# The running counts of rows per expert added by VectorE instead of GpSimd

### What does this kernel compute?

```python
x = x + xattn(ctx, ctx, layernorm(x))            # x: 32 x 256 x 256
...
scores = softmax(einsum('bsd,ed->bse', x, Wg))   # 8 experts
rw, sel = top_k(scores, 2)
routing_mask = one_hot(sel, 8).sum(2)
...
sorted_indices = argsort(combined)               # by batch and expert
counts = routing_mask.sum(1)                     # rows per expert
...
out = (restored * rw[..., None, None]).sum(2)
return einsum('bsd,od->bso', rms_norm(out, gnorm_w), Wo)
```

### Which lines change?

Both additions to `MACC` move from GpSimd's program to VectorE's, one before and one behind VectorE's product `ROW`. GpSimd keeps the subtraction `D21`, whose wait now names the fourth of the ten routing steps (`M2v`) instead of the tenth (`MASK`).

```diff
                 m, on = i - 4, 4 <= i < NG + 4
                 if on:
-                    wait(g, S["routex"], 10 * m + 10)
-                    g.tensor_tensor(MACC[:, m % 2, 1, :], MACC[:, m % 2, 0, :], MASK[:, 0, 1, :], ALU.add)\
-                        .then_inc(S["macc"], 1)
+                    wait(g, S["routex"], 10 * m + 4)
                     g.tensor_tensor(D21[:, m * TG:(m + 1) * TG], M2v[:, :], M1v[:, :], ALU.subtract)\
                         .then_inc(S["d21"], 1)
-                    wait(g, S["macc"], 2 * m + 1)
-                    g.tensor_tensor(MACC[:, 1 - m % 2, 0, :], MACC[:, m % 2, 1, :], MASK[:, 1, 1, :], ALU.add)\
-                        .then_inc(S["macc"], 1)
...
                 m, on = i - 4, 4 <= i < NG + 4
                 if on:
+                    wait(dve, S["routex"], 10 * m + 10)
+                    V.tensor_tensor(MACC[:, m % 2, 1, :], MACC[:, m % 2, 0, :], MASK[:, 0, 1, :], ALU.add)\
+                        .then_inc(S["macc"], 1)
                     wait(dve, S["sig2a"], m + 1)
                     V.tensor_tensor(ROW[:, m % 3, 0:TPB, D:2 * D], ps[:, 4:6, 0:D], EQ[:, 0], ALU.mult)\
                         .then_inc(S["rowq"], 1)
+                    wait(dve, S["macc"], 2 * m + 1)
+                    V.tensor_tensor(MACC[:, 1 - m % 2, 0, :], MACC[:, m % 2, 1, :], MASK[:, 1, 1, :], ALU.add)\
+                        .then_inc(S["macc"], 1)
```

### What does the profiler show before the change?

How to read it: one execution, slowest core, us unless ns; L and a number is a source line. 1 busy time by engine, 2 the same in 40 slices (tenths; PEclk the granted TensorE clock), 3 DMA queues, 4 the chain that set the end, 5 groups by cost and what they waited for, 6 DMA issues and landing times.

```text
span 1657.8 us, 44768 instructions
## 1 busy us (share of the span) xinstructions
PE 1579.7 (95%) x11915; PEld 1313.5 (79%) x11916; DVE 1203.2 (73%) x3341; ACT 1043.4 (63%) x2621; POOL 1036.4 (63%) x2341
## 2 busy tenths in 40 slices
PE   7999971999999999999999999999999999999889
PEld 6888860788888888888888888888888888888777
DVE  5999863677777777777777777777777777777633
ACT  3888770666666666666666666666666666666455
POOL 2477774566666666666666666666666666666633
PEclk9999995999999999999999999999999999999989
DMA  5697744122222222222222222222222222222266
GB/s 171 210 343 269 274 154 179 33 39 48 38 44 42 38 48 38 41 45 38 47 38 40 46 38 46 40 38 48 38 45 41 38 48 38 41 45 38 30 193 216
DMA packets 73420, 136.17 MB, mean 82 GB/s; under 512 B 9377, under 2 KB 30497, under 8 KB 72353
## 3 DMA queue, kind: packets, MB, share of 16 engines
q1 hardware_dynamic: 39088, 75.74, 15.7%
q0 software_dynamic: 29680, 51.53, 15.1%
q10 hardware_dynamic: 4608, 8.39, 1.3%
HBM read 62.97 MB, written 72.65 MB: 82 GB/s over the span
## 4 chain that ended last, share of the span: by engine, by line
PE 91%; POOL 3%; DMA 2%; issue 1%; DVE 1%; SPq 1%; ACT 1%; DVEq 0%; POOLq 0%; ACTq 0%
PE ps L806 14%; PE ps L533 14%; PE ps L757 8%; PE ps L776 6%; PE ps L797 6%; PE ps L741 5%; PE ps L794 5%; PE ps L732 5%; PE ps L773 4%; PE ps L783 4%; PE ps L749 4%; PE ps L833 3%; PE ps L785 3%; PE ps L647 1%; PE ps L628 1%
## 5 line engine op out<-in xcount | busy, mean ns | idle before, releaser
L479 POOL DMA_INDIRECT exp_d<-OV,IDO x135 | 229.3, 1698 | 58.6 <-issue 48.9
L806 PE MATMUL ps<-W,XT 128*128 x540 | 263.2, 610 | 1.0 <-ACT XT L972 0.9
L966 ACT ACTIVATE SG<-LS 128x256 f32<-128x256 f32 x135 | 56.3, 417 | 200.7 <-DVE LS L1397 200.7
L453 POOL TENSOR_TENSOR FAC<-EF 128x2 f32<-128x2 f32 x135 | 26.6, 197 | 227.3 <-ACT EF L980 227.3
L1380 DVE SCALAR_TENSOR_TENSOR ST<-SP_,CONT,ps 64x256 f32<-64x256 f32 x270 | 129.5, 480 | 51.8 <-PE ps L732 47.5
L757 PE MATMUL ps<-W,XT 128*128 x540 | 152.9, 406 | 0.0
L797 PE MATMUL ps<-KV,TM 128*128 128x64 f32 x1080 | 151.1, 263 | 0.0
L776 PE MATMUL ps<-SIN,AM 128*128 128x64 f32 x1080 | 150.3, 262 | 0.0
L994 ACT ACTIVATE SP_<-ST,FAC 128x256 f32<-128x256 f32 x270 | 122.5, 501 | 37.3 <-PE ps L797 37.1
L806 PEld LDWEIGHTS ps<-W,XT 128*128 128x128 f32 x540 | 92.8, 192 | 66.5 <-issue 66.5
L797 PEld LDWEIGHTS ps<-KV,TM 128*128 128x128 f32 x1080 | 143.2, 193 | 0.0
(11 more groups left out here) (236 smaller groups left out, 4672.2 us busy)
## 6 DMA issues: line engine op xcount, KB each, us to landing
X<-rows_d SPq DMA_DIRECT2D x135, 258.0 KB, 2.7
X<-in_x SPq DMA_DIRECT2D x32, 256.0 KB, 5.5
exp_d<-wtmp SPq DMA_DIRECT2D x8, 1024.0 KB
W<-exp_d SPq DMA_DIRECT2D x32, 256.0 KB, 2.7
out<-W ACTq DMA_DIRECT2D x32, 256.0 KB, 2.5
W<-in_wfkvT SPq DMA_DIRECT2D x8, 768.0 KB, 6.9
rows_d<-PADR SPq DMA_DIRECT2D x16, 258.0 KB, 2.5
CTX<-in_ctxT SPq DMA_DIRECT2D x16, 154.0 KB, 3.5
```

Of the source, the lines that this page charges most:

```text
L479: g.indirect_dma_start(exp_d, bass.IndirectOffsetOnAxis(ap=IDO[:, w, :], axis=0), OV[:, w, :], None, compute_op=ALU.add).then_inc(S[f"d_o{ ...
L806: last = mm(ps[:, 6, :], XT[:, w, k, :], W[:, k, bass.ds(e * (3 * D), 2 * D)], start=(k == 0), stop=(k == KT - 1))
```

### How long did it take before?

| what | us |
| --- | --- |
| median of 3 runs (lowest, highest) | 1661.67 (1659.86, 1662.4) |
| the profiled execution, its own time | 1659.59 |
| its span in the trace | 1657.8 |
| TensorE busy in the span | 1579.7 |
| VectorE busy in the span | 1203.2 |
| ScalarE busy in the span | 1043.4 |
| GpSimd busy in the span | 1036.4 |

### Did it help?

Change in run time: -0.35%.

The changed kernel takes 1655.66 us (median of 10 runs, 1650.7 to 1657.09), against 1661.11 us for the kernel before in its 10 runs. The ratio is 0.9965 with a 95% interval of 0.9956 to 0.9973: faster by 0.35%, or 5.8 us by the ratio. The profiled execution took 1656.01 us, with a span of 1654.2 us.

A forecast was written before the change was run, and what follows sets the result against it. TensorE was taken to set the pace up to about 207 us, then GpSimd's queue of scatters. The terms 3.9 + 1.0 made about 5 us, taken from 1661.7 to give 1656.6 us, range 1653.5 to 1660.0 us.

The forecast's parts named there:

- The term of 3.9 us: At the last pair: the rank matmuls start near 253.5 us, 3.9 us earlier, and all that follows moves up with them.
- 4.8 us of room: End of the phase: scatters, over by 277.71 us, move up about 1 us too, leave 4.8 us and do not cap the gain.
- four pairs should give about 1 us: Draining stretch, from 207 us on: GpSimd's queue, the chain of waits, loses about 0.3 us per pair, so about 1 us.
- worth nothing: Full stretch, where TensorE is always busy: GpSimd's shorter queue gains nothing on the path; VectorE's waits absorb 0.2 to 0.3 us per pair.
- The rival of 1663 us: Full stretch: VectorE passes 0.3 us for each of some 11 pairs, 3.3 us, to TensorE; with its second half, about 1663 us.
- Its second half: The rival's other part: GpSimd's earlier W product delays VectorE's small operations by as much again as 3.3 us, eating the gain.

### Why was the prediction right, and where its account was not?

**The total.** About 5 us less were forecast, 1656.6 us, with a range of 1653.5 to 1660.0 us. Measured were 1655.66 us and a ratio of 0.9965, so 5.8 us (4.5 to 7.3 us). (1661.7 - 5 is 1656.7 and not 1656.6; nothing hangs on it.) The total came out because a first term that gave back 0.6 us and a second one that was too small and in the wrong place made up for each other; that part is luck.

**The main cause** is the place of the last pair's count. Before, TensorE's rank matmuls for the last pair (line 636) came 4.37 us behind the start of VectorE's last MASK (line 1177), because the addition stood in GpSimd's queue behind three scatters of about 1.27 us each. On VectorE it runs right behind MASK, and TensorE starts after 0.42 us. The tables, the padding and the start of the second phase hang on it: from the last MASK to the first matmul of the second phase it was 33.06 us before and 29.72 us after, 3.3 us less. With the last pair alone left on GpSimd, the 4.27 us and the 32.75 us came back and 2.0 us of gain remained. Three kernels had the last pair counted by VectorE while GpSimd still waited for MASK; they gained 1.8, 3.2 and 4.3 us by their ratios, 3.1 us in the mean.

**It was the queue, not the speed of the engine.** With both additions still on GpSimd, but behind one scatter instead of four, the rank matmuls started 0.51 us behind the last MASK, and the kernel gained 2.7 us. The additions themselves take 0.282 and 0.192 us on GpSimd (medians of the first and the second one) and 0.156 and 0.152 us on VectorE; differences of at most 0.13 us do not explain a gap of 3.95 us. The Trainium skill, "GPSIMD Engine Reference", section 4.1, advises VectorE for elementwise additions, since GpSimd is about twice slower with two inputs. In this trace, with 8 elements per partition, it is 1.3 to 1.8 times slower.

**The term of 3.9 us was right as a gap, and a part was given back.** The forecast was that the rank matmuls start 3.9 us earlier and that all behind them moves up as much. The gap shrank by 3.95 us. The padding, which SyncE writes next, then took longer: from the start of its first register load to its landing 12.55 us instead of 11.82 us. It now starts at 265.97 us instead of 270.66 us, while GpSimd's last scatters are issued up to 271.87 us, so the two run beside each other for 5.9 us instead of 2.1 us. With the last pair back on GpSimd it took 11.59 us again. That the scatters slow the padding down is likely from this, but was not tested by itself.

**The scatters did not cap the gain.** The forecast was that they end early enough, with 4.8 us of room, read from a line at 277.71 us. That line is the last of the operations behind VectorE's wait. The wait itself was over at 276.17 us before and 275.68 us after, 2.8 us ahead of the padding's landing at 278.52 us. They moved up by 0.5 us, not by the 1 us that was said.

**The step that failed is the other term, "four pairs should give about 1 us" in the draining stretch (from 207 us on), and "worth nothing" in the full one ahead of it.** Its size came out at about 2 us, and its place is the opposite. With the last pair left on GpSimd, moving the other fifteen gained 2.0 us (0.7 to 3.5 us by the interval). In the draining stretch the two traces show nothing: GpSimd needed 56.32 us before and 56.58 us after from its copy of KEY near 200 us to the last one. Before the change the chain of waits ran almost wholly through GpSimd's queue from 213 to 257 us, as was said; after it, it runs there mostly through TensorE, ScalarE, VectorE and the landings of scatters, so a shorter queue alone moved nothing. One of VectorE's additions was held up beside a GpSimd operation and cost 1.35 us in that chain. Eight matmuls that take 1.78 us at a granted clock of 1.00 took 2.82 and 3.65 us in it, where the clock was 0.81 (230 to 235 us) and 0.50 (240 to 245 us).

The gain was there by 202 us: ScalarE's longest wait for scatters ended at 202.79 us before and 201.31 us after, and the longest idle time of TensorE, which waits for ScalarE there, was 3.3 us before and 2.2 us after. What was overlooked is that GpSimd waited for MASK, up to 0.86 us at a time, with its scatters queued behind, and that ScalarE waits for scatters of three pairs back before it fills a row buffer. ScalarE's wait, from 60 to 205 us, was 5.7 us before and 3.5 us after, and TensorE's wait for ScalarE behind it 4.5 and 2.2 us. ScalarE's was 4.1 to 5.1 us in the four other kernels in which GpSimd still waits for MASK, and 3.4 us in the other one in which it does not. With GpSimd's wait for MASK alone put back into the changed kernel, the gain was 3.2 us instead of 5.8 us.

**VectorE's added work cost TensorE nothing in the full stretch, as forecast.** TensorE is busy 41.0 of 41.0 us between 124 and 165 us before and after, with 269 matmuls in both and VectorE up from 37.61 to 38.28 us. The rival of 1663 us, VectorE passing its load on, did not come about. Its second half, that GpSimd's earlier product on W holds up VectorE's small operations, came true in part: the median of the first of the two MASK operations rose from 0.191 to 1.050 us, while the second one, held up to 0.935 us before, now takes at most 0.174 us. Up to 205 us this cost TensorE nothing that shows; the 1.35 us above came behind that.

**How firm the two shares are.** The 3.3 us of the last pair are the same within 0.4 us in the four traces in which VectorE adds it. The second share rests on less: 2.0 us by timings with intervals of about 1.5 us either way, and single traces. The steadiest mark in these is GpSimd's twelfth copy of KEY, near 200 us and ahead of the draining stretch. Counted from the first copy, it comes after 151.1 to 151.8 us in the five kernels in which GpSimd waits for MASK, and after 150.2 and 150.4 us in the two in which it does not: about 1.2 us in the mean.

Up to the last MASK it is 203.4 to 206.7 us in the five, and 202.9 and 203.1 us in the two, but two kernels with the same program up to there differ by 2.5 us, so little can be built on that. ScalarE's wait is as loose: three kernels with the same program up to 205 us show 5.7, 5.1 and 4.1 us. That there is a second share is shown; its size, and that it reaches the time through ScalarE's wait alone, are not.

TensorE's clock is a rival for a part of it. From 205 to 210 us the granted clock was 0.60 with the last pair alone moved and 0.59 with the wait for MASK alone put back, against 0.77 before and 1.00 after, and these two have the latest last MASK. Yet it was 1.00 too in one kernel that keeps the wait, so the wait does not decide it alone. How much of the second share belongs to the wait and how much to the two additions' 0.3 us was not settled either: the wait alone put back, and wait and additions together put back (4.3 us of gain), have overlapping intervals.

### What carries over to other kernels?

A small operation that others wait for should not stand in a queue of long ones: look for the last use, where nothing follows to hide the delay, and ask what the operation stands behind, not how fast its engine is. When an operation leaves a queue, its waits leave with it; look at what stood behind those waits and who waits for that. An engine with spare time can still delay the bound one through buffers that come free late.

### What did the runs show that was not expected?

VectorE's additions of 8 elements per partition take 0.156 us in the median, but one took 1.43 us. In the timeline of the kernel after it ends as GpSimd's product on W ends (217.11 and 217.08 us):

```profile
215.29 0.47 DVE L1177 TENSOR_TENSOR SM<-SS,MX 128x308 f32<-128x308 f32 x1
215.36 1.72 POOL L383 TENSOR_TENSOR W<-W,vtmp 128x768 f32<-128x768 f32 x1
215.68 1.43 DVE L1182 TENSOR_TENSOR MACC<-MACC,MASK 128x8 f32<-128x8 f32 x1
217.03 0.68 DVE L1185 TENSOR_TENSOR ROW<-ps,EQ 128x512 f32<-128x512 f32 x1
```

This one lay in the chain of waits, with 1.35 us. The same happens to MASK (line 1162 before: 0.191 us in the median, 1.458 us at most). The operation SM, which began 0.07 us ahead of the product, kept its 0.47 us. The Trainium skill, "GPSIMD Engine Reference", section 8, says that GpSimd shares its SBUF interfaces with VectorE and that instructions with two SBUF inputs contend. The trace agrees: the addition that began behind the product ended with it.

In the draining stretch TensorE fell to the lower of its two clock levels after idling until ScalarE had filled a row buffer, 5.60 us before and 4.25 us after. From 240 to 245 us the granted clock was 0.51 before and 0.50 after, which is 1.2 GHz. Eight matmuls of line 623 took 3.65 us there, against 1.78 us near 204 us, where the granted clock was 1.00 (chain of the kernel after):

```profile
204.42 1.78 PE ps L623 x8
...
241.53 3.65 PE ps L623 x8
```

When it falls differs from kernel to kernel. With the last pair alone moved, these matmuls took 3.10 us already at 206.48 us, at a place where the trace of before shows 1.78 us for the same program.
